# Expert outputs added to gathered residual rows and scattered as finished rows, and query and key rows loaded by two transfers per batch

**Profiler page.** One profiled execution on the slowest core, in us unless ns is written; L12 is line 12 of the kernel. 1 busy time (PEld: TensorE's weight loads), 2 busy tenths in 40 slices (PEclk: granted clock), 3 DMA queues, 4 the chain that ended last, 5 costly groups with the idle time before them and its releaser, 6 DMA issues.

```text
span 701.4 us, 15127 instructions
## 1 busy us (share of the span) xinstructions
PE 583.7 (83%) x5153; PEld 392.9 (56%) x5157; DVE 484.6 (69%) x1186; ACT 391.4 (56%) x828; POOL 229.9 (33%) x387
## 2 busy tenths in 40 slices
PE   5978899999984499576799998989799999754991
PEld 3755256655563399454356565645456555543991
DVE  5677778888647167689656767677778887571674
ACT  3555167777741165147366777667777777411650
POOL 6906500000003555204243334543232311035452
PEclk9999699999986699899799999999999999965997
DMA  3177754333011111205744335353535330111114
GB/s 95 3 251 183 164 147 94 85 71 70 2 37 45 41 36 35 79 0 147 187 137 99 85 70 130 70 129 70 130 70 126 74 70 3 45 40 39 37 38 135
DMA packets 56403, 59.04 MB, mean 84 GB/s; under 512 B 10344, under 2 KB 49160, under 8 KB 53160
## 3 DMA queue, kind: packets, MB, share of 16 engines
q1 hardware_dynamic: 52968, 52.56, 30.7%
q0 software_dynamic: 2496, 5.12, 2.4%
q10 hardware_dynamic: 864, 0.39, 0.2%
HBM read 38.92 MB, written 18.74 MB: 82 GB/s over the span
## 4 chain that ended last, share of the span: by engine, by line
PE 63%; DVE 11%; ACT 7%; DMA 7%; another core or an unknown queue 4%; issue 3%; POOL 3%; SPq 1%; ACTq 0%; DVEq 0%; POOLq 0%
PE bank L789 12%; PE bank L756 10%; PE bank L727 8%; PE bank L1323 6%; PE bank L1334 5%; DMA QS<-MT 3%; PE bank L805 3%; PE bank L740 2%; PE bank L319 2%; ACT PR L885 2%; PE bank L819 2%; DMA KS<-k_parts 2%; DVE HAT L275 1%; PE bank L314 1%
## 5 line engine op out<-in xcount | busy, mean ns | idle before, releaser
L885 ACT ACTIVATE PR<-bank 128x512 f32<-128x512 f32 (+1 forms) x384 | 208.2, 562 | 110.8 <-PE bank L756 101.6
L961 DVE TENSOR_REDUCE MN<-bank 128x2 f32<-128x512 f32 x256 | 167.8, 688 | 49.2 <-PE bank L727 47.6
L756 PE MATMUL bank<-QS,KS 128*128 128x256 bf16 (+1 forms) x768 | 140.8, 266 | 13.8 <-ACT PR L885 10.1
L789 PE MATMUL bank<-PR,VP 128*32 128x256 f32 (+1 forms) x1536 | 116.3, 376 | 2.5 <-POOL PR L1043 2.0
L727 PE MATMUL bank<-KS,QS 126*128 126x256 bf16 x512 | 102.2, 282 | 5.3 <-DVE MN L961 4.8
L756 PEld LDWEIGHTS bank<-QS,KS 128*128 128x128 bf16 x768 | 69.7, 99 | 39.6 <-ACT PR L885 20.6
L948 DVE TENSOR_REDUCE MN<-bank 128x2 f32<-128x512 f32 (+1 forms) x96 | 64.4, 688 | 37.9 <-PE bank L742 37.3
L1334 PE MATMUL bank<-W,PR 128*128 x368 | 55.2, 290 | 14.9 <-issue 13.2
L1054 POOL COPY VP<-V 128x64 f32<-128x64 f32 x64 | 15.1, 242 | 156.4 <-PE bank L789 156.4
L727 PEld LDWEIGHTS bank<-KS,QS 126*128 126x128 bf16 x512 | 43.2, 104 | 40.3 <-DVE MN L961 22.0
L1524 POOL DMA_INDIRECT moe_out<-PR,IDS x46 | 45.6, 990 | 48.8 <-DVE PR L1500 48.2
(11 more groups left out here) (284 smaller groups left out, 952.3 us busy)
## 6 DMA issues: line engine op xcount, KB each, us to landing
QS<-q_parts SPq DMA_DIRECT2D x66, 192.0 KB
KS<-k_parts SPq DMA_DIRECT2D x66, 192.0 KB
q_parts<-QP SPq DMA_DIRECT2D x24, 192.0 KB, 4.6
k_parts<-KP SPq DMA_DIRECT2D x10, 384.0 KB, 4.9
q_parts<-QP SPq DMA_DIRECT2D x24, 128.0 KB, 4.8
W<-in_w SPq DMA_DIRECT2D x1, 2048.0 KB, 12.7
hat_rows<-HAT SPq DMA_DIRECT2D x8, 256.0 KB, 3.3
XT<-moe_out SPq DMA_DIRECT2D x8, 256.0 KB, 3.5
```

The costliest lines, as they stand in the source:

```text
L756: last = pe.matmul(d, KS[:, bass.ds(slot_of(b) + n * S + kt * P, P)], QS[:, bass.ds(slot_of(b) + n * S + lo, S - lo)], start=True, stop=True)
L789: last = pe.matmul(bank[4 if q < 2 else 7][32 * j:32 * j + 32, lo:S], VP[:, (kt * H + h) * 32:(kt * H + h + 1) * 32], PR[:, (n % 8) * CH + ...
L885: act.activation(PR[:, (n % 8) * CH:(n % 8) * CH + w], bank[2 + n % 2][:, 0:w], ACT.Exp, scale=HEAD_SCALE).then_inc(s["exped"], 1)
L961: dve.tensor_reduce(out=o, in_=bank[n % 2][:, :].rearrange("p (t k) -> p t k", k=S), axis=AX_X, op=ALU.max, negate=True).then_inc(s["maxed ...
```

**Timings so far.**

- median of 3 runs: 703.08 us (702.55 to 707.34)
- profiled execution: 703.14 us, its span 701.4 us
- mean granted TensorE clock: 0.918
- TensorE matmul, busy: 583.7 us (83%)
- VectorE, busy: 484.6 us (69%)
- ScalarE, busy: 391.4 us (56%)
- GpSimd, busy: 229.9 us (33%)
- indirect DMAs: results scattered / rows gathered: 46 / 32
- transfers into QS / KS from DRAM: 66 of 192 KB and 6 of 96 KB each

**Task.**

```python
def reference(...):
    x = L0_attn_a_x                                    # (8, 256, 128)
    x = x + _L0_attn_a_ref(_layernorm(x, axis=-1), L0_attn_a_Qw, L0_attn_a_Kw, L0_attn_a_Vw)
    x = x + _L0_ffn_ref(_layernorm(x, axis=-1), ...)
    x = x + _L0_attn_b_ref(_layernorm(x, axis=-1), ...)
    x = x + _L0_ffn_ref(_layernorm(x, axis=-1), ...)   # the same weights again
    return x

def _L0_ffn_ref(x, ...):                               # NH, E, F = (16, 8, 512), D = 8
    hn = _layernorm(x, ln1_g, ln1_b)
    q = (hn @ wq + bq).reshape(b, s, NH, D).transpose(0, 2, 1, 3)
    k = (hn @ wk + bk).reshape(b, s, NH, D).transpose(0, 2, 1, 3)
    v = (hn @ wv + bv).reshape(b, s, NH, D).transpose(0, 2, 1, 3)
    attn = jax.nn.softmax(jnp.einsum('bhqd,bhkd->bhqk', q, k) / jnp.sqrt(jnp.float32(D)), axis=-1)
    o = jnp.einsum('bhqk,bhkd->bhqd', attn, v).transpose(0, 2, 1, 3).reshape(b, s, h)
    x = x + (o @ wo + bo)
    hn2 = _layernorm(x, ln2_g, ln2_b).reshape(-1, h)
    idx = jnp.argmax(hn2 @ gate_w + gate_b, axis=-1)
    mid = jax.nn.relu(jnp.einsum('th,ehf->etf', hn2, w1) + b1[:, None, :])
    y = jnp.einsum('etf,efh->eth', mid, w2) + b2[:, None, :]
    moe = y[idx, jnp.arange(hn2.shape[0])]
    return x + moe.reshape(b, s, h)
```

**Modification.** Both the normalized rows and the rows of the whole residual X+U are stored to DRAM, side by side, and one gather of 1 KB rows brings both. Of every pair's result, the rows that belong to the pair's expert (column OWN, 0 or 1) are added on VectorE to the gathered residual of the pair's tile, whose number is read from SBUF into a register. GpSimd scatters each tile once, 16 in place of 23 scatters, in the first layer into the DRAM buffer from which X is loaded, in the second into the output. The additions of X and U move ahead of the expert steps. Query and key rows of a batch are loaded by one transfer each, where there were three each. The buffer of results has 2 places in place of 8.

```diff
-NY = 8
+NY = 2
 E1 = E + 1
 WARM = 16
 DENSE = 12
 SLOTS = 3
 SLOT = H * S
+ROWS = 9 * DH
...
-        hat_rows = [nc.dram_tensor(f"hat_rows{i}", (T, P), F32, kind="Internal") for i in range(2)]
-
-        moe_out = nc.dram_tensor("moe_out", (T + NR * P, P), F32, kind="Internal")
+        hat_rows = [nc.dram_tensor(f"hat_rows{i}", (T, 2 * P), F32, kind="Internal") for i in range(2)]
+
+        moe_out = nc.dram_tensor("moe_out", (T, P), F32, kind="Internal")
 
 
         X = sb("X", [P, T])
         HAT = sb("HAT", [P, T])
-        U = sb("U", [P, T])
-        V = sb("V", [P, T])
+        UV = sb("UV", [P, 2 * T])
+        U, V = UV[:, 0:T], UV[:, T:2 * T]
...
-        XS = [V[:, i * P:(i + 1) * P] for i in range(NT)]
+        XROW = [UV[:, 2 * i * P:(2 * i + 2) * P] for i in range(NT)]
+        XS, YROW = ([x[:, h * P:(h + 1) * P] for x in XROW] for h in range(2))
...
-        PAIR1 = KP[:, NT * 2 * NT:NT * 2 * NT + NT * 3 * NR]
+        PAIR1 = KP[:, NT * 2 * NT:NT * 2 * NT + NT * NR]
...
+        def whole_residual(dve, c):
+
+            c4 = slice(c * CH, (c + 1) * CH)
+            dve.tensor_tensor(X[:, c4], X[:, c4], U[:, c4], ALU.add).then_inc(s_post["xu"], 1)
...
+                    if n == 11 and not now and before:
+                        for c in range(EARLY // 4):
+                            whole_residual(dve, c)
...
-                for i in range(3):
-                    rows = slice(3 * DH * i, 3 * DH * (i + 1))
-                    sp.dma_start(QS[rows, o + lo:o + hi],
-                                 bass.AP(q_parts, (QPARTS * (b % B) + i) * PB + lo, [[SLOT, 3 * DH], [1, hi - lo]])).then_inc(sem, 16)
-                    sp.dma_start(KS[rows, o + lo:o + hi],
-                                 bass.AP(k_parts, 3 * (b % B) * PB + lo, [[SLOT, 3 * DH], [1, hi - lo]])).then_inc(sem, 16)
+                for dst, src, first, stride in ((QS, q_parts, QPARTS * (b % B), PB), (KS, k_parts, 3 * (b % B), 0)):
+                    sp.dma_start(dst[0:ROWS, o + lo:o + hi],
+                                 bass.AP(src, first * PB + lo, [[stride, 3], [SLOT, ROWS // 3], [1, hi - lo]])).then_inc(sem, 16)
...
-                    at_least(pe, s["y"], i - 1)
+                    at_least(pe, s["out"], i - 1)
...
-                pe.wait_ge(s["done"], 1)
+                pe.wait_ge(s["back0"], 16)
...
+            whole_residual(dve, NC - 1)
...
-            pair = PAIR1.rearrange("p (t k i) -> p t k i", k=3, i=NR)
-            dve_then(dve, dve.tensor_tensor(pair[:, :, 0, :],
-                                            KAP[:, :].rearrange("p (t o) -> p t o", o=1).to_broadcast([P, NT, NR]),
-                                            I24[:, :].rearrange("p (o i) -> p o i", o=1).to_broadcast([P, NT, NR]),
-                                            ALU.is_equal))
-            dve.tensor_scalar(pair[:, :, 1, :], pair[:, :, 0, :], COL[:, :], None, ALU.mult)
-            dve.tensor_tensor(pair[:, :, 2, :], pair[:, :, 0, :],
-                              J128[:, :].rearrange("p (t o) -> p t o", o=1).to_broadcast([P, NT, NR]),
-                              ALU.mult).then_inc(s["pair1"], 1)
-
-            def pair_ids():
+            dve.tensor_tensor(PAIR1.rearrange("p (t i) -> p t i", i=NR),
+                              KAP[:, :].rearrange("p (t o) -> p t o", o=1).to_broadcast([P, NT, NR]),
+                              I24[:, :].rearrange("p (o i) -> p o i", o=1).to_broadcast([P, NT, NR]),
+                              ALU.is_equal).then_inc(s["pair1"], 1)
+
+            def own_rows():
                 dve.wait_ge(s["pair_sums"], 1)
-                dve_then(dve, dve.tensor_copy(SUMS[:, :], bank[5][:, 0:3 * NR]))
-                some, at, of = (SUMS[:, k * NR:(k + 1) * NR] for k in range(3))
-                dve.tensor_tensor(GF[:, :], at, of, ALU.add)
-                dve_then(dve, dve.scalar_tensor_tensor(out=EF[:, :], in0=some, scalar=-1.0, in1=DUMP[:, :],
-                                                       op0=ALU.add, op1=ALU.mult))
-                dve.tensor_tensor(IDS[:, :], GF[:, :], EF[:, :], ALU.subtract).then_inc(s["ids"], 1)
+                dve_then(dve, dve.tensor_copy(OWN[:, :], bank[5][:, 0:NR]))
+
+            def evict(i):
+                dve.wait_ge(s["down"], i + 1)
+                dve.tensor_tensor(YS[i % NY], bank[6 + i % 2][:, 0:P], B2R[:, bass.ds(expert[i] * P, P)], ALU.add)\
+                    .then_inc(s["out"], 1)
+
+            def add_own(i):
+                tau = dve.value_load(TAU[0:1, i:i + 1], min_val=0, max_val=NT - 1)
+                dve.wait_ge(s["out"], i + 1)
+                at_least(dve, s["y"], i)
+                row = UV[:, bass.ds(tau * (2 * P) + P, P)]
+                dve.scalar_tensor_tensor(out=row, in0=YS[i % NY], scalar=OWN[:, i:i + 1], in1=row,
+                                         op0=ALU.mult, op1=ALU.add).then_inc(s["y"], 1)
+
             for k in range(1, NR + 2):
                 i = k - 1
                 if i < NR:
@@ -1491,56 +1497,45 @@
                     expert.append(expert_reg(dve, i))
                     first_weights(i)
                 if k == 2:
-                    pair_ids()
-                i = k - 2
-                if 0 <= i < NR:
-                    dve.wait_ge(s["down"], i + 1)
-                    if i >= NY:
-                        dve.wait_ge(rows[f"out{i % NY}"], 16 * (turn * scatters[i % NY] + i // NY))
-                    dve.tensor_tensor(YS[i % NY], bank[6 + i % 2][:, 0:P], B2R[:, bass.ds(expert[i] * P, P)], ALU.add)\
-                        .then_inc(s["y"], 1)
-            for c in range(NC):
-                c4 = slice(c * CH, (c + 1) * CH)
-                dve.tensor_tensor(X[:, c4], X[:, c4], U[:, c4], ALU.add).then_inc(s["xu"], 1)
-            dve.wait_ge(s["xu"], NC)
-            if last_layer:
-                for c in range(NC):
-                    returned(dve, s, c)
-
-        def returned(dve, s, c):
-            c4 = slice(c * CH, (c + 1) * CH)
-            dve.wait_ge(s[f"back{c}"], 16)
-            dve.tensor_tensor(X[:, c4], X[:, c4], GATH[:, c4], ALU.add).then_inc(s["done"], 1)
-
-        def ffn_post_pool(pool, s, turn, hr):
-            pool.wait_ge(rows["stored"], 16 * NC * (turn + 1))
+                    own_rows()
+                if k >= 3:
+                    add_own(k - 3)
+                if k >= 2:
+                    evict(k - 2)
+            add_own(NR - 1)
+
+        def ffn_post_pool(pool, s, turn, hr, dst):
+            pool.wait_ge(rows["stored"], 32 * NC * (turn + 1))
             pool.wait_ge(s["gids"], 1)
             for i in range(NT):
-                pool.indirect_dma_start(XS[i], None, bass.AP(hr, 0, [[P, T], [1, P]]),
+                pool.indirect_dma_start(XROW[i], None, bass.AP(hr, 0, [[2 * P, T], [1, 2 * P]]),
                                         bass.IndirectOffsetOnAxis(GIDS[:, i:i + 1], 0)).then_inc(rows[f"in{i}"], 16)
-            pool.wait_ge(s["ids"], 1)
-            for i in range(NR):
-                pool.wait_ge(s["y"], i + 1)
-                pool.indirect_dma_start(bass.AP(moe_out, 0, [[P, T + NR * P], [1, P]]),
-                                        bass.IndirectOffsetOnAxis(IDS[:, i:i + 1], 0), YS[i % NY], None)\
-                    .then_inc(rows[f"out{i % NY}"], 16)
+            for i in range(NT):
+                pool.wait_ge(s["y"], i + E)
+                pool.indirect_dma_start(bass.AP(dst, 0, [[P, T], [1, P]]),
+                                        bass.IndirectOffsetOnAxis(GIDS[:, i:i + 1], 0), YROW[i], None)\
+                    .then_inc(rows["out"], 16)
 
         def ffn_post_sp(sp, s, turn, hr, last_layer):
+
+            def store(src, half, c):
+                sp.dma_start(bass.AP(hr, 2 * c * CH * P + half * P, [[2 * P, P], [2 * P * P, CH // P], [1, P]]),
+                             src[:, c * CH:(c + 1) * CH].rearrange("p (t c) -> p t c", c=P)).then_inc(rows["stored"], 16)
+
+            sp.wait_ge(s["xu"], EARLY // 4)
+            for c in range(EARLY // 4):
+                store(X, 1, c)
             for c in range(NC):
                 sp.wait_ge(s["v_hat"], 4 * c + 4)
-                sp.dma_start(bass.AP(hr, c * CH * P, [[P, P], [P * P, CH // P], [1, P]]),
-                             HAT[:, c * CH:(c + 1) * CH].rearrange("p (t c) -> p t c", c=P)).then_inc(rows["stored"], 16)
-            for i in range(NY):
-                sp.wait_ge(rows[f"out{i}"], 16 * scatters[i] * (turn + 1))
-            for c in range(NC):
-                sp.dma_start(GATH[:, c * CH:(c + 1) * CH].rearrange("p (t c) -> p t c", c=P),
-                             bass.AP(moe_out, c * CH * P, [[P, P], [P * P, CH // P], [1, P]])).then_inc(s[f"back{c}"], 16)
-            if last_layer:
+                store(HAT, 0, c)
+            sp.wait_ge(s["xu"], NC)
+            store(X, 1, NC - 1)
+            sp.wait_ge(rows["stored"], 32 * NC * (turn + 1))
+            sp.wait_ge(rows["out"], 16 * NT * (turn + 1))
+            if not last_layer:
```

(49 more changed lines are left out.)

**Predicted.** TensorE was taken to pace the expert stages, a chain of transfers and additions the end and the way between layers. End -9, between layers -2, loads -3, steps +2.5 sum to -11.5: 691.5 us, 8 in 10 between 685.5 and 698.5.

**After the run.** New time over old: 1.2527, so slower.

The changed kernel takes 884.28 us (median of 10 runs, 879.38 to 888.83) where the kernel before takes 707.36 us (10 runs, 700.64 to 708.84). The ratio is 1.2527, with a 95% interval of 1.2483 to 1.257: a quarter slower, where 691.5 us was forecast.

A forecast was written before the change was run, and what follows sets the result against it.

The forecast's parts named there:

- the bytes stay: Query and key loads: six issues 0.4 us apart become two, last key transfer issued some 1.6 us earlier; about -3 us.
- The end of the kernel: Behind the last scatter: about 10 us of reload, additions and store fall away, update adds some 0.7; net -9 us.
- Between the layers: Ahead of the second layer's statistics: four additions of 0.70 us leave the chain, the update takes 0.7 back; net -2 us.
- The expert steps: VectorE in 46 steps: update of about 0.28 us fits idle time, second register load can show; 0.05 us each, +2.5 us.
- The way to the other side that was named: Expert steps: exposed register load makes VectorE's step 2.27 us, adding 17 us, about 706 us; slower by over 1%: 0.06.

**Why the prediction was wrong.**

The forecast was 691.5 us, with a range of 685.5 to 698.5, and the kernel took 884.28 us. One step failed, and it carries nearly all of the error: 180.4 us more in the two stretches with the loads, where 3 less were forecast. (The sum started from 703.08 us, the median of three of the ten runs whose median is 707.36.)

- **The step that failed: "the bytes stay", so merging the loads is worth about -3 us.** It took a transfer's duration from its bytes and looked only at the issues saved. The merged transfer writes its source as 3 x 24 rows where each of the three it replaces was 24 rows. With the outermost count 3 the packets under way at a time fell from twelve to three, the DMA share in a load from 0.70 to 0.17, the rate from 158 to 70 GB/s, and the load of a batch (1.18 MB) went from 8 to 18 us, counted from its first issue. With the two merged loads as the only change the kernel took 885.36 us; with six loads put back in the changed kernel it took 701.26 us; with six transfers of the same bytes and rows as before, whose source was written as 3 x 8 rows (kept apart by a padding of 512 bytes), it took 886.88 us; with two transfers written as 72 rows, read from other places of the same tensors, it took 694.6 us. And the reload of X between the layers, whose source has three dimensions with 128 outermost, ran at a DMA share of 1.00. So the outermost count of 3 in the source is the main cause, and not the number or size of transfers, the zero stride of the keys, the third dimension as such, or the residual rows.
- **Why 10 us a load cost 180 us.** Loads had been off the critical path, apart from some near the start of a layer. The next load is issued only after the maxima of an earlier batch have come back through a small transfer, and TensorE reaches those only once the load in flight has landed. With 18 us to land, load, scores, maxima and the small transfer became one loop of 24.1 us. The two attention stretches grew by 61.9 and 118.5 us for 8 and 16 batches, 7.5 us a batch; TensorE waited in turn, and its mean granted clock in the second one fell from 0.96 to 0.84.
- **Three and twelve of sixteen.** The packets under way and the DMA shares of the loads agree: three packets and 0.17 to 0.18 with an outermost count of 3, where 3/16 is 0.19; twelve packets and 0.70 to 0.73 with 24 or 72 rows, where 12/16 is 0.75. Why it is twelve with 24 rows and with 72 alike was not shown, and which engines they were, no row here shows.
- **The end of the kernel: right in kind, 1.8 us short.** Scattering finished rows straight to the output was to save 9 us net. From the last eviction to the end of the span it went from 13.2 to 6.0 us, so 7.2. The 10.1 us from the issue of the reload to the end did fall away. But the last scatter is issued 1.0 us later after the eviction, where 0.7 was forecast for the update, and from its issue to the end of the span it takes 4.4 us, where from its issue to the reload it had been 2.6. These 1.8 us were not in the sum, and what they are made of stays open.
- **Between the layers: the size right, the place of the additions not quite.** Four additions, 0.70, 0.61, 0.60 and 0.60 us, leave the chain and the update comes in; -2 was forecast, and the stretch went from 36.2 to 34.2 us. But only one of them lay ahead of the statistics; the three others stood between the statistics of the later chunks.
- **The expert steps: the mechanism right, the size half of it.** VectorE's second register load was to show a little, 0.05 us a step, 2.5 us in all. An ordinary step went from 1.90 to 1.97 us, with 0.43 us of issue ahead of the update and no wait for TensorE left in it. The two expert stages grew by 3.0 and 2.4 us. From first to last eviction they grew by 6.2 us together, as the mean step went from 1.91 to 2.05 us (0.14 in place of 0.05), and from the gather ids to the first eviction they became 0.8 us shorter. Why four or five steps of a stage now take 2.3 to 3.1 us, where one or two did, was not followed.
- **The start was not in the forecast and is not put to the change.** The first query load came 3.6 us later in the profiled execution of the changed kernel. TensorE's granted clock had been 1.00 there before, and was at 0.50 from 44 us on now; TensorE had been busy for 2.05 of the 4 us ahead of that in both. The window of 48 to 52 us, before and changed:

```profile
48.00:52.00 4.00, 3.60 (x21) 2.64 (x22) 3.61 (x12) 3.13 (x5) 0.00 (x0) 1.00 1.04 292
```

```profile
48.00:52.00 4.00, 3.98 (x12) 2.22 (x11) 2.64 (x11) 1.56 (x2) 0.00 (x0) 0.50 1.05 296
```

  It was 0.50 there as well in the kernel whose only change was the merging of the loads, which begin later, and in the changed kernel with six loads put back. What brings it down is open; the kernel before itself runs between 700.64 and 708.84 us.
- **The way to the other side that was named,** a register load exposed for 0.6 us a step and a kernel of 706 us, did not come: the gap is 0.43 us and most of it fits in time that was idle.

With six loads put back, the profiled execution of the changed kernel adds up so: the end -7.2, between the layers -2.0, the expert stages +4.2, the attention -1.4, and the start +3.9, together -2.5 us (spans of 701.4 and 698.8 us). The timed ratio, 0.9954 (0.9912 to 0.9996), is 3.2 us. That part of the change, without the merged loads, is a gain of half a per cent; the forecast had -8.5 us for it.

**What to carry to other kernels.**

Before transfers are merged, write down the outermost count of both sides before and after: with the bytes unchanged, a source with a leading 3 took a load here from twelve packets under way to three, from a DMA share of 0.70 to 0.17, and from 8 to 18 us. If the chain turns to one transfer while the DMA share falls, look at the share in one load beside its outermost count: here it was 0.17 to 0.18, 2.7 to 2.9 of sixteen engines, with a count of 3, and 0.70 to 0.73 with 24 or 72. And a load that hides behind work today may be part of a loop that issues the next load; ask how much longer it may take before that loop sets the pace.

**What the runs showed of the hardware.**

- A packet of 8 KB took 0.31 us with three under way in the changed kernel, and 0.62 us with twelve in the kernel before. With three under way a load ran at 70 GB/s, 23 GB/s for each; with twelve (24 or 72 rows, shares of 0.70 to 0.73) at 158 to 173 GB/s, 13 to 14 GB/s for each. Four times the packets under way gave 2.3 to 2.5 times the rate, for rows of 8 KB from DRAM to SBUF.
- An issue on SyncE with nothing held up took 0.68 to 0.70 us for loads whose source had the outermost count 3, of 192 KB and of 576 KB alike, and 0.29 to 0.37 us where it had 24 or 72. With a third dimension and a large count outermost it was short: in the changed kernel a store of 384 KB from KP to k_parts, three dimensions with 128 outermost, was issued in 0.36 to 0.45 us with nothing held up. No load with another small count was run.
- Two transfers of 576 KB gave 8.9 us over six of 192 KB in the two attention stretches of one profiled execution each, with much the same share (0.71 and 0.73) in a load: more than the 1.6 us of issue at the start of each layer. The two read from other places, so not all of it need be the count of transfers.
